# Expert stage of a decoder layer: 40 blocks of 128 rows, with up and down products issued in turns

## The edit

Blocks become 128 rows (`SW = P`), and their number 4096/128 + 8 = 40. The `up` and `down` functions are replaced by one loop over the 8 chunks of the inner width: each chunk issues 6 up matmuls of block n (now 128 moving columns) and 3 down matmuls of block n-1 (256 moving columns as before), two to one. The turn of block n+1 comes in the middle of that loop. `e_h` gets two buffers, and VectorE's order within a step is changed. Loads, stores, gelus and evictions handle 128 rows each.

```diff
-SW = 2 * P
-ST = SW // P
+SW = P
+HB2 = IC // 2
 SLOT_BLOCKS = B * P * TOP // SW + E
...
+            def chunk(n, m, p, e_up, e_down, early_up, early_down):
+                up, down = e_up is not None, e_down is not None
+                if up:
+                    if m == 0:
+                        pe.wait_ge(f_tev, n + 1)
+                    if m % 2 == 0 and not early_up:
+                        pe.wait_ge(f_gelu, 4 * n - 3 + m // 2)
+                    u_dst = bank[m // 2][:, (m % 2) * SW:(m % 2 + 1) * SW]
...
+                if down:
+                    if m == 0 and not early_down:
+                        pe.wait_ge(f_yev, n - 2)
+                    if m % HB2 == 0:
+                        pe.wait_ge(f_lo, 2 * n + m // HB2 - 1)
+                    d_dst = bank[5 - p][:, 0:D]
...
+                if up:
+                    mm(u_dst, u_hi[0], x_hi[0], start=True, stop=False, skip_group_check=True)
+                    mm(u_dst, u_hi[0], x_lo[0], start=False, stop=False, skip_group_check=True)
+                if down:
+                    mm(d_dst, h_hi, d_w[:, 0:D], start=(m == 0), stop=False, skip_group_check=True)
+                if up:
+                    mm(u_dst, u_hi[1], x_hi[1], start=False, stop=False, skip_group_check=True)
+                    mm(u_dst, u_hi[1], x_lo[1], start=False, stop=False, skip_group_check=True)
+                if down:
+                    mm(d_dst, h_lo, d_w[:, 0:D], start=False, stop=False, skip_group_check=True)
+                if up:
+                    mm(u_dst, u_lo[0], x_hi[0], start=False, stop=False, skip_group_check=True)
+                    last = mm(u_dst, u_lo[1], x_hi[1], start=False, stop=True, skip_group_check=True)
                     if m % 2 == 1:
                         last.then_inc(f_g1, 1)
...
+                if down:
+                    last = mm(d_dst, h_hi, d_w[:, D:2 * D].bitcast(F16), start=False, stop=(m == IC - 1), skip_group_check=True)
+                    if m == IC - 1:
+                        last.then_inc(f_g2, 1)
+
+            def up_and_down(n, e_up, e_down, p, half, first):
+                for m in range(IC):
+                    chunk(n, m, p, e_up, e_down, False, first)
+                    if m == HB2 - 1:
+                        turn(n + 1, half, 1 - p, False)
...
-                up(n, e_n, 1, False)
-                turn(n + 1, half, 0, False)
-                down(n - 1, e_before, 0, first)
+                up_and_down(n, e_n, e_before, 1, half, first)
...
             def fstep(n, half, p):
+                yev(n - 2, half, p, False)
+                split(n - 1, 1, 1 - p, False)
                 xTev(n + 1, 1 - p)
-                split(n, p, False)
-                yev(n - 1, half, 1 - p, False)
+                split(n, 0, p, False)
```

More of the change, by code:

```diff
@@ L177, in build @@
         XTf = XT[:].rearrange("p c t -> p (c t)")
-        e_h = wk[:, 0:IC * SW]
+        e_h = [wk[:, i * IC * SW:(i + 1) * IC * SW] for i in range(2)]
         e_hi = [XTf[:, i * I:(i + 1) * I].bitcast(BF16) for i in range(2)]
         e_lo = [XTf[:, (2 + i) * I:(3 + i) * I].bitcast(F16) for i in range(2)]
-        e_xb = [stg[:, i * ST * D:(i + 1) * ST * D].bitcast(BF16) for i in range(2)]
-        e_xT = [stg[:, (2 + i) * ST * D:(3 + i) * ST * D].bitcast(BF16) for i in range(2)]
-        e_y = [wk[:, IC * SW + i * ST * D:IC * SW + (i + 1) * ST * D] for i in range(2)]
+        e_xb = [stg[:, i * D:(i + 1) * D].bitcast(BF16) for i in range(2)]
+        e_xT = [stg[:, (2 + i) * D:(3 + i) * D].bitcast(BF16) for i in range(2)]
+        e_y = [wk[:, 2 * IC * SW + i * D:2 * IC * SW + (i + 1) * D] for i in range(2)]
         RING = 8
@@ L273, in _ @@
             sp.wait_ge(r_zero, 1)
-            sp.dma_start(xs.rearrange("(n p) w -> p n w", p=P), zrow.unsqueeze(1).broadcast_to([P, SB * ST, 2 * D])).then_inc(r_zero, 16)
+            sp.dma_start(xs.rearrange("(n p) w -> p n w", p=P), zrow.unsqueeze(1).broadcast_to([P, SB, 2 * D])).then_inc(r_zero, 16)
             def load_context(b):
@@ L308, in fload @@
                     sp.wait_ge(f_turn, n - 1)
-                sp.dma_start(e_xb[p].rearrange("p (r w) -> p r w", r=ST),
-                             xs[bass.ts(n, SW), :].rearrange("(r p) w -> p r w", p=P)).then_inc(f_ld[p], 16)
+                sp.dma_start(e_xb[p], xs[bass.ts(n, SW), :]).then_inc(f_ld[p], 16)
             def fstore(n, half, p):
                 sp.wait_ge(f_yev, n + 1)
-                sp.dma_start(ys[bass.ts(n, SW), :].rearrange("(r p) d -> p r d", p=P),
-                             e_y[p].rearrange("p (r d) -> p r d", r=ST)).then_inc(f_st[p], 16)
+                sp.dma_start(ys[bass.ts(n, SW), :], e_y[p]).then_inc(f_st[p], 16)
             sp.wait_ge(r_scat, 16 * TOP * B)
@@ L320, in _ @@
             fload(1, 0, 1, False)
-            with sp.Fori(1, SB // 2) as i:
-                fload(2 * i, i, 0, True)
-                fload(2 * i + 1, i, 1, True)
+            fload(2, 1, 0, True)
+            fload(3, 1, 1, True)
+            fload(4, 2, 0, True)
+            with sp.Fori(1, SB // 2 - 2) as i:
                 fstore(2 * i - 2, i, 0)
+                fload(2 * i + 3, i, 1, True)
                 fstore(2 * i - 1, i, 1)
-            fstore(SB - 2, 0, 0)
-            fstore(SB - 1, 0, 1)
+                fload(2 * i + 4, i, 0, True)
+            fstore(SB - 6, 0, 0)
+            fload(SB - 1, 0, 1, True)
+            for n in range(SB - 5, SB):
+                fstore(n, 0, n % 2)
             sp.wait_ge(f_z, 16)
@@ L756, in turn @@
                     for c in range(DC):
[L757 to L760, removed]
+                        k = part * DC + c
+                        last = nc.tensor.transpose(bank[6][:].bitcast(dt)[:, k * P:(k + 1) * P],
+                                                   e_xb[p].bitcast(dt)[:, k * P:(k + 1) * P], one[:])
@@ L761, in turn @@
                 last.then_inc(f_turn, 1)
[L763 to L767, removed]
-                        pe.wait_ge(f_gelu, 4 * n - 3 + m // 2)
[L769 to L776, removed]
+            def chunk(n, m, p, e_up, e_down, early_up, early_down):
[4 more added lines that the diff above has]
+                    if m % 2 == 0 and not early_up:
+                        pe.wait_ge(f_gelu, 4 * n - 3 + m // 2)
+                    u_dst = bank[m // 2][:, (m % 2) * SW:(m % 2 + 1) * SW]
+                    u_hi = [w1x[:, bass.ds(e_up * (2 * DC * I) + c * I + m * P, P)] for c in range(DC)]
+                    u_lo = [w1x[:, bass.ds(e_up * (2 * DC * I) + (DC + c) * I + m * P, P)].bitcast(F16) for c in range(DC)]
+                    x_hi = [e_xT[p][:, c * SW:(c + 1) * SW] for c in range(DC)]
+                    x_lo = [e_xT[p][:, (DC + c) * SW:(DC + c + 1) * SW].bitcast(F16) for c in range(DC)]
+                if down:
[4 more added lines that the diff above has]
+                    d_dst = bank[5 - p][:, 0:D]
+                    d_w = w2x[:, bass.ds(e_down * (IC * 2 * D) + m * 2 * D, 2 * D)]
+                    h_hi, h_lo = e_hi[1 - p][:, m * SW:(m + 1) * SW], e_lo[1 - p][:, m * SW:(m + 1) * SW]
+                if up:
[11 more added lines that the diff above has]
+                    last = mm(u_dst, u_lo[1], x_hi[1], start=False, stop=True, skip_group_check=True)
@@ L809, in two @@
                 e_before = pe.snap(r_down, min_val=0, max_val=E - 1)
-                up(n, e_n, 1, False)
-                turn(n + 1, half, 0, False)
-                down(n - 1, e_before, 0, first)
+                up_and_down(n, e_n, e_before, 1, half, first)
                 e_next = expert(n + 1)
-                up(n + 1, e_next, 0, False)
-                turn(n + 2, half, 1, False)
-                down(n, e_n, 1, first)
+                up_and_down(n + 1, e_next, e_n, 0, half, first)
                 pe.reg_load(r_up, bexp[0:1, bass.ds(n + 2, 1)])
@@ L822, in _ @@
             pe.reg_load(r_up, bexp[0:1, 1:2])
-            up(0, pe.snap(r_down, min_val=0, max_val=E - 1), 0, True)
+            for m in range(IC):
+                chunk(0, m, 0, pe.snap(r_down, min_val=0, max_val=E - 1), None, True, True)
             turn(1, 0, 1, False)
@@ L828, in _ @@
             e_last = pe.snap(r_up, min_val=0, max_val=E - 1)
-            up(SB - 1, e_last, 1, False)
-            down(SB - 2, pe.snap(r_down, min_val=0, max_val=E - 1), 0, False)
-            down(SB - 1, e_last, 1, False)
+            for m in range(IC):
+                chunk(SB - 1, m, 1, e_last, pe.snap(r_down, min_val=0, max_val=E - 1), False, False)
+            for m in range(IC):
+                chunk(SB, m, 0, None, e_last, False, False)
             pe.wait_ge(r_b2, 64)
@@ L1036, in _, with fgelu @@
             A(caT, bank[7][:], ACT.Copy).then_inc(r_caTev, 1)
-            def fgelu(n, early):
+            def fgelu(n, p, early):
                 e = act.value_load(bexp[0:1, bass.ds(n, 1)], min_val=0, max_val=E - 1)
@@ L1043, in fgelu @@
                         act.wait_ge(f_g1, 4 * n + 1 + m // 2)
```

(51 more changed lines are left out.)

## The computation

```
probs = softmax(gelu(x @ rw1) @ rw2);  wgt, idx = top_k(probs, 2)
for e in range(8):
    Ye = gelu(x @ w1[e] + b1[e]) @ w2[e] + b2[e]      # w1: 256x1024, w2: 1024x256
    Ce = gelu(b1[e]) @ w2[e] + b2[e]
    for k in range(2):
        mask = idx[..., k] == e
        out += any(mask) * wgt[..., k] * where(mask, Ye, Ce)
```

## Where the time went without the edit

| what | value |
|---|---|
| median of the runs | 711.1 us |
| profiled execution: its own time, its span | 712.54 us, 710.8 us |
| TensorE busy in the span, matmuls | 551.9 us (78%), 5566 |
| VectorE, ScalarE busy in the span | 387.8 us (55%), 268.9 us (38%) |
| before the expert stage (343 to 380 us): TensorE busy, granted clock | 0.69 us, 0.50 |
| 380 to 420 us: TensorE busy, granted clock | 35.80 us, 0.88 |
| 420 to 620 us: TensorE busy, granted clock | 200.00 us, 1.00 |
| 620 to 667 us: TensorE busy, granted clock | 34.47 us, 0.88 |
| in the stage, TensorE's wait at L772 for the evicted transposes (L1415) | 4.2 us in all, the longest 3.3 us |
| L1425, VectorE's cast to bf16, 128x1024 | 686 ns each |
| L1415 and L1433, VectorE's evictions, one bank each | 691 and 692 ns each |

### One profiled run, no edit

The page is one execution under the profiler, slowest core; times in us unless marked ns, Lnnn a source line. Parts: engine busy times, 40 slices in busy tenths (PEclk is TensorE's granted clock), DMA queues, the critical chain, the costliest instruction groups (busy, mean ns, idle before and its releaser), DMA issues.

```text
span 710.8 us, 15975 instructions
## 1 busy us (share of the span) xinstructions
PE 551.9 (78%) x5566; PEld 449.4 (63%) x5567; DVE 387.8 (55%) x772; ACT 268.9 (38%) x555; POOL 175.8 (25%) x166
## 2 busy tenths in 40 slices
PE   4767789999999999760005999999999999996440
PEld 4535656677777777560004789898998998985110
DVE  0252847888898888738001353544534535442664
ACT  0011535777768777660002233233232332330022
POOL 1900203352534444301770000000000000001773
PEclk9975578999999999955556999999999999999555
DMA  8910012122221313000222011011110111101343
GB/s 284 360 57 0 1 62 93 63 95 93 82 100 63 119 61 121 32 0 7 103 105 68 28 47 60 15 59 59 44 59 30 44 59 44 59 30 37 106 144 108
DMA packets 41711, 53.36 MB, mean 75 GB/s; under 512 B 3921, under 2 KB 36849, under 8 KB 41425
## 3 DMA queue, kind: packets, MB, share of 16 engines
q1 hardware_dynamic: 38272, 42.33, 18.1%
q0 software_dynamic: 3120, 8.52, 3.8%
q10 hardware_dynamic: 288, 2.10, 0.8%
HBM read 34.06 MB, written 18.87 MB: 74 GB/s over the span
## 4 chain that ended last, share of the span: by engine, by line
PE 55%; DVE 18%; issue 9%; POOL 9%; ACT 5%; DMA 3%; DVEq 0%; POOLq 0%; ACTq 0%; SPq 0%
PE bank L772 6%; PE bank L773 6%; PE bank L776 6%; PE bank L793 6%; PE bank L794 6%; PE bank L792 6%; DVE work L1188 4%; POOL x_by_slot L419 4%; POOL work L435 4%; DVE rmax L1181 2%; PE bank L605 2%; PE bank L455 2%; PE bank L618 2%; PE bank L667 2%; PE bank L758 2%
## 5 line engine op out<-in xcount | busy, mean ns | idle before, releaser
L1046 ACT ACTIVATE work<-bank,b1s 128x256 f32<-128x256 f32 x192 | 80.6, 471 | 175.3 <-PE bank L776 175.3
L794 PE MATMUL bank<-w_hi_bf_lo_f,XT 128*128 x384 | 104.7, 273 | 0.0
L792 PE MATMUL bank<-w_hi_bf_lo_f,XT 128*128 x384 | 104.7, 273 | 0.0
L793 PE MATMUL bank<-w_hi_bf_lo_f,XT 128*128 x384 | 104.7, 273 | 0.0
L1415 DVE COPY stage<-bank 128x1024 uint16<-128x1024 uint16 x24 | 16.6, 691 | 153.2 <-PE bank L758 153.2
L772 PE MATMUL bank<-stage,w_hi_bf_lo_f 128*128 128x256 bf16 x384 | 96.5, 278 | 4.2 <-DVE stage L1415 4.2
L773 PE MATMUL bank<-stage,w_hi_bf_lo_f 128*128 128x256 f16 x384 | 96.6, 278 | 0.0
L389 POOL TENSOR_TENSOR w_hi_bf_lo_f<-stage,w_hi_bf_lo_f 128x1024 f32 (+1 forms) x32 | 68.2, 2132 | 114.1 <-ACT w_hi_bf_lo_f L960 114.1
L776 PE MATMUL bank<-stage,w_hi_bf_lo_f 128*128 128x256 bf16 x384 | 74.8, 277 | 0.0
L424 POOL DMA_INDIRECT XT<-y_by_slot,zidx x1 | 1.0, 988 | 279.5 <-DMA y_by_slot<-work 279.5
L1427 DVE TENSOR_TENSOR XT<-work,XT 128x1024 f16<-128x1024 f32 x48 | 58.8, 1225 | 1.7
(11 more groups left out here) (243 smaller groups left out, 1214.2 us busy)
## 6 DMA issues: line engine op xcount, KB each, us to landing
stage<-in_w SPq DMA_DIRECT2D x32, 512.0 KB, 3.3
x_by_slot<-w_hi_bf_lo_f SPq DMA_DIRECT2D x1, 6144.0 KB, 22.4
stage<-x_by_slot SPq DMA_DIRECT2D x24, 256.0 KB, 2.8
y_by_slot<-work SPq DMA_DIRECT2D x24, 256.0 KB, 2.1
XT<-in_xT ACTq DMA_DIRECT2D x2, 1024.0 KB, 6.4
X<-in_x SPq DMA_DIRECT2D x1, 2048.0 KB, 11.7
out_x<-X SPq DMA_DIRECT2D x16, 128.0 KB, 1.7
w_hi_bf_lo_f<-in_wqx SPq DMA_DIRECT2D x1, 512.0 KB, 7.6
```

The costliest lines, as they stand in the source:

```text
L792: mm(dst, hi, w[:, 0:D], start=(m == 0), stop=False)
L793: mm(dst, hi, w[:, D:2 * D].bitcast(F16), start=False, stop=False)
L794: last = mm(dst, lo, w[:, 0:D], start=False, stop=(m == IC - 1))
L1046: last = A(e_h[:, m * SW:(m + 1) * SW], bank[m // 2][:, (m % 2) * SW:(m % 2 + 1) * SW], ACT.Gelu, bias=b1s[:, bass.ds(e * IC + m, 1)])
```

## On the chip

Run time went up by 5.8%.

The changed kernel takes 752.28 us (median of 4 runs, 751.43 to 752.36), the kernel before 711.39 us (4 runs). The ratio is 1.058, 95% interval 1.056 to 1.060: slower by about 41 us, where 669 us had been forecast. The profiled execution took 752.36 us, its span is 750.4 us.

The account below looks back on a forecast made before the run. TensorE's streamed columns were taken to bound the expert stage: 40 blocks of 5.48 us (219 us) replace 24 of 10.9 us (262 us). Saving 43 us, less 1 us of net loss, from 711.39 us gave 669 us, range 662 to 681.

Parts of the forecast that it names:

- What counts is the number of columns that TensorE streams: Expert stage: TensorE, busy 60.00 of 60 us, sets the pace, so a block costs 5.48 us after, 10.9 us before.
- A matmul of 128 columns costs 0.055 us: Expert stage, TensorE: cost goes by columns, 0.055 us each as for eight transposes in 0.44 us, with weight loads overlapping.
- The saving of 43 us from 1,024 rows of padding: Expert stage: 5,120 rows instead of 6,144 take 219 us instead of 262, all on the path that sets the end.
- The thinner slack of gelu and split: Down's second half waits for the preceding step's split: ready about 2.2 us into the step, needed at 2.6; should just hold.
- The way to the slower side: Expert stage: 98 ns weight loads stop overlapping, 7.4 us a block, kernel about 747 us; chance of slower by over 0.3%: 0.04.

## Looking back

### Why the prediction was wrong

**The main cause.** TensorE's own instruction stream became what sets the pace of the expert stage. Most matmuls there have a register instruction ahead of them that works out the weights' address from the expert's number. A block needs 48 of them, of 256 rows as of 128: 32 for its up products (four for each of 8 chunks) and 16 for its down products. Before, these 48 stood under 10.9 us of matmuls, those of a block of 256 rows; after, under 5.5 us, those of a block of 128. In the changed kernel a chunk with six of them took 0.745 us, 0.124 us for each with its share of the chunk's nine matmuls. By that, an estimate, 48 take 6.0 us: little more than half of a block's time before, and more than the matmuls need after. With constant weight addresses in the loop (every block then uses one expert's weights), and the loads, waits and matmuls kept, the kernel took 666.24 us (one run) instead of 752.28.

**"What counts is the number of columns that TensorE streams": this step failed.** It was read from TensorE being busy 60 of 60 us at the full clock. That holds as long as the matmuls are long enough for the sequencer to keep ahead, and the change halved the columns of half of them. For a step (up of one block, down of the block before, the transposes of the next) 5.48 us had been forecast; 7.78 us were measured on average, and 5.54 us with constant addresses. Of the 2.24 us between these, 0.9 us lie in the first seven chunks and the transposes, and 1.34 us in the last chunk with the step's end. There the load of the next expert number, its register instructions and every second time the loop's branch stand bare, as no matmuls are queued while they run. The trace of the kernel before had the count: lines L772 (up) and L792 (down) from 440 to 640 us (count, ns, first and last start):

```profile
L772 PE MATMUL bank<-stage,w_hi_bf_lo_f x299: 272/273/273, 439.8 to 639.7; 128*128 128x256 bf16 x150
...
L772 PEldq FUSED_REGOPS  x294: 46/46/51, 440.3 to 637.8; - x147
...
L792 PE MATMUL bank<-w_hi_bf_lo_f,XT x288: 272/273/273, 443.9 to 634.6; 128*128 x144
L792 PEldq FUSED_REGOPS  x78: 46/46/51, 443.5 to 639.9; - x78
L792 PEldq ALU_OP  x72: 32/32/32, 453.4 to 630.1; - x72
```

L772 has a register instruction for nearly each of its matmuls, L792 for about half: 16 matmuls a block, two for each of 8 chunks of the inner width, and 8 addresses, which served both sets of 128 rows (L793 likewise). They cost nothing there, as six up matmuls took 0.65 us and their four register instructions fit under that.

**A matmul of 128 columns costs 0.055 us: right, but only where nothing has to be computed ahead of it.** It was taken from eight transposes, whose addresses are constants. With constant weight addresses the up products run at that rate as well (0.05 to 0.06 us between starts). With computed addresses, and up and down no longer in turns, the six up matmuls of a chunk took 0.52 us, 0.087 us each. The Trainium skill, "TensorE: Matmul & The Clock Gate", section "Back-to-back issue gap", gives about 81 ns sustained for a matmul of 128 columns. The run with constant addresses, at 55 ns, differs, and the measurement decides.

**The saving of 43 us from 1,024 rows of padding: the size was right, for matmuls that nothing holds up.** With constant addresses the kernel is 44 us under the kernel before.

**The thinner slack of gelu and split: it holds.** With constant addresses TensorE is busy 60 of 60 us at 5.53 us a step, so no wait for the split shows there. The last split of a block ended 1.95 us after the step's start (484.11 to 486.06 us), where 2.2 us had been estimated, and was needed at 2.88 us. The gelu was not halved, though, as that estimate had it: 364 ns against 471 before.

**The way to the slower side, weight loads of 98 ns that no longer overlap, named 747 us: near in time, wrong in cause.** With constant addresses every load is still there, alternation and all, and a chunk takes 0.66 us. With the alternation undone the kernel stays slow, at 743.73 us, which this way can't explain. That 747 us lies near 752.28 is chance.

**What went missing in the sum is a term for instructions that aren't matmuls.** The load of the expert number (0.30 us) and the branch (0.21 us) cost nothing before: TensorE was busy for 200.00 us from 440 to 640 us. After, they stand bare at the step's ends: with the load left out alone the kernel took 724.69 us. That effect depends on the address instructions, which leave no matmuls queued. With constant addresses the load is still made, and a step's end loses at most 0.05 us.

Left open: whether the halved blocks pay with correct, computed addresses, if fewer register instructions are needed for them. It wasn't tried.

### What to carry to other kernels

Before matmuls are cut into narrower ones, count what the engine's sequencer has to do for each of them: address instructions, waits, register loads, branches. They don't show in the busy time, and here they were free only while the matmuls of the same stretch lasted longer. Count them per block and not per row: here a block of half the rows needed as many. An engine that reads as 100% busy says nothing of how close its instruction stream is behind; look for the sequencer's instructions by line, and compare their number per unit of work with the time that one unit will have after the change.

### What the runs showed of the hardware

Where register instructions of 46 or 32 ns set the pace, about 0.124 us pass for each, with the one and a half matmuls that go with it (0.745 us for six and nine matmuls, 0.52 us for four and six). A matmul that shares the address of the one ahead of it has none, although its address lies in a register too, and follows at 0.06 us. A register load of 0.30 us costs nothing while matmuls are queued, and stands bare where they aren't. And TensorE can alternate matmuls of 128 and 256 columns, each with its own weights, at the rate of the columns alone (0.66 us for six narrow and three wide).
